# Listing twelve expert tiles at the tenth pair, and running the second FFN inside the second attention's block

## The edit

After ten pairs, 20 x 128 rows are placed, which make at least twelve full tiles. VectorE lists these twelve in 22 small operations, spread over the pairs that follow, which for that leave the loop; SyncE loads their rows then. The remaining 27 tiles are listed after the last pair. The FFN becomes a class whose methods are called inside the attention's block: the first tiles' work stands between the last pair's attention and routing. Its buffers lie in weights of the first FFN, its banks are those of the attention, the transposed hidden values have one bank in place of two, and the last pair has its own row and slot buffers. The filler matmuls at the end are gone.

```diff
+EARLY_STEPS = 4
+EARLY = EARLY_STEPS * TILES_STEP
+EARLY_PAIRS = 10
+LEFT = TILES - EARLY
...
             def _(sp):
-                sp.wait_ge(ends_ready, 5)
-                starts = row_starts(nc, k, mybir.EngineType.SP, 0)
+                sp.wait_ge(early_listed, EARLY_LISTED)
+                sp.wait_ge(scattered, 32 * EARLY_PAIRS)
+                for i in range(EARLY_STEPS):
+                    load_rows(nc, sp, k, i, k.early_landed)
+                sp.wait_ge(rows_listed, 1)
                 sp.wait_ge(scattered, 16 * B)
-                for v in range(TILES_STEP):
-                    load_row(sp, k, v, starts[v], k.first_rows[v])
+                for i in range(EARLY_STEPS, ffn.STEPS):
+                    load_rows(nc, sp, k, i, k.rows_landed[i % 2], i // 2 - 2)
...
             def _(dve):
-                with dve.Fori(1, PAIRS - 1) as i:
+                with dve.Fori(1, EARLY_PAIRS + 1) as i:
+                    for u in range(2):
+                        step(2 * i + u, u, i - 1)
+                for i in range(EARLY_PAIRS + 1, EARLY_PAIRS + 3):
+                    for u in range(2):
+                        step(2 * i + u, u, i - 1, listed=12 * (i - EARLY_PAIRS - 1) + 6 * u if i == EARLY_PAIRS + 1 or u == 0 else 18)
+                with dve.Fori(EARLY_PAIRS + 3, PAIRS - 1) as i:
...
                 for part in range(2):
                     chosen_out(j, part)
+                ffn.hidden(dve, 1, 0)
+                ffn.results(dve, 0, 1)
                 ranks_out(j)
                 for part in range(4):
                     put(j, part)
+                ffn.hidden(dve, 1, 1)
+                for part in range(3):
+                    list_left(part)
+                ffn.transposed_lo(dve, 2)
...
             def _(pool):
                 deviations(PAIRS - 1)
                 scatter(PAIRS - 1)
-                pool.wait_ge(scattered, 16 * B)
+                ffn.store_all(pool, out)
...
             def _(pe):
-                for u in range(2):
-                    step(B - 2 + u, u, PAIRS - 2, left=1 - u)
+                step(B - 2, 0, PAIRS - 2, left=1)
+                pe.wait_ge(early_listed, EARLY_LISTED)
+                ffn.read_experts(0, EARLY_STEPS)
+                pe.wait_ge(k.down_landed, 16 * len(CHUNKS))
+                step(B - 1, 1, PAIRS - 2, left=0)
+                ffn.first_products(pe, 0, 1)
                 for m in range(6, 8):
                     weigh(B - 1, 1, m)
-                keep_awake(nc, k, b_bank[0], 10)
-                pe.wait_ge(x_done, B + 2)
+                ffn.transpose(pe, 1)
+                ffn.transpose_hidden(pe, 0)
+                ffn.first_products(pe, 0, 2)
+                ffn.transpose_hidden(pe, 1)
+                pe.wait_ge(summed, 16 * B + 2)
+                ffn.second_product(pe, 0)
                 for v in range(2):
                     route_transpose(PAIRS - 1, v)
-                keep_awake(nc, k, b_bank[0], 2)
+                ffn.first_products(pe, 1, 0)
                 route_logits(PAIRS - 1)
-                keep_awake(nc, k, b_bank[0], 5)
+                ffn.transpose_hidden(pe, 2)
+                ffn.transpose(pe, 2)
+                ffn.second_product(pe, 1)
+                ffn.first_products(pe, 1, 1)
                 route_ranks(PAIRS - 1)
-                keep_awake(nc, k, b_bank[0], 4)
-                pe.wait_ge(slots_ready, PAIRS)
-                keep_awake(nc, k, b_bank[0], 15)
-                pe.wait_ge(ends_ready, 5)
-                pe.wait_ge(scattered, 16 * B)
-                keep_awake(nc, k, b_bank[0], 12)
...
+                for i in range(2, EARLY_STEPS):
+                    ffn.tensor_step(pe, i)
+                pe.wait_ge(codes_listed, 1)
+                ffn.read_experts(EARLY_STEPS, ffn.STEPS)
+                for i in range(EARLY_STEPS, ffn.STEPS + 1):
+                    ffn.tensor_step(pe, i)
```

More of the change, by code:

```diff
@@ L996, in _, with __init__, part, banks @@
                         last.then_inc(back_done, 1)
-def second_attention(nc, k):
+class SecondFfn:
+    U = TILES_STEP
+    STEPS = TILES // TILES_STEP
+    RESULTS = 3
+    def __init__(self, nc, ctx, k):
+        self.nc, self.k = nc, k
+        U = self.U
+        self.WIDE = len(CHUNKS) * P
+        first = k.w2[:, :, :, :].rearrange("p e c n -> p (e c n)")
+        second = k.w1[:, 4:8, :].rearrange("p e n -> p (e n)")
+        at = 0
+        def part(width):
+            nonlocal at
+            at += width
+            return first[:, at - width:at]
+        self.hn = part(U * P).rearrange("p (v n) -> p v n", v=U)
+        self.T_hi, self.T_lo = (part(U * P).bitcast(F16).rearrange("p (b n) -> p b n", b=2) for _ in range(2))
+        self.silu, self.hid = (part(2 * I1).rearrange("p (b n) -> p b n", b=2) for _ in range(2))
+        self.hidT = part(2 * self.WIDE).rearrange("p (b n) -> p b n", b=2)
+        self.rows_last = part(2 * ROW).rearrange("p (v n) -> p v n", v=2)
+        self.result = second[:, 0:self.RESULTS * U * P].rearrange("p (b v n) -> p b v n", b=self.RESULTS, v=U)
+        self.taker = ctx.enter_context(nc.sbuf_tensor("f1_taker", [P, 2], F32))
+        self.token = ctx.enter_context(nc.sbuf_tensor("f1_token", [P, self.RESULTS, U], mybir.dt.uint32))
+        names = ("taker_ready hn_ready T_moved T_hi_ready T_lo_ready gate_done up_done "
+                 "silu_ready hid_ready hidT_moved hidT_ready down_done token_ready result_ready stored_0 stored_1 stored_2").split()
+        (self.taker_ready, self.hn_ready, self.T_moved, self.T_hi_ready, self.T_lo_ready, self.gate_done, self.up_done,
+         self.silu_ready, self.hid_ready, self.hidT_moved, self.hidT_ready, self.down_done, self.token_ready, self.result_ready,
+         *self.stored) = (ctx.enter_context(nc.semaphore("f1_" + name)) for name in names)
+        self.experts = {}
+    def banks(self, t, out, gate, up, hT):
+        self.t_bank, self.out_bank, self.gate_bank, self.up_bank, self.hT_bank = t, out, gate, up, hT
+    def row(self, n, first=0, end=P):
+        return self.k.x_sb[:, n, first:end]
+    def transposed_lo(self, dve, i):
+        U, p = self.U, i % 2
+        dve.wait_ge(self.T_hi_ready, U * i + U)
+        self.nc.vector.tensor_tensor(self.T_lo[:, p, :], self.t_bank[:, 0:U * P], self.T_hi[:, p, :], ALU.subtract).then_inc(self.T_lo_ready, U)
+    def hidden(self, dve, i, v):
+        n = self.U * i + v
+        w = n % 2
+        dve.wait_ge(self.up_done, n + 1)
+        dve.wait_ge(self.silu_ready, n + 1)
+        self.nc.vector.tensor_tensor(self.hid[:, w, :], self.up_bank[w][:, 0:I1], self.silu[:, w, :], ALU.mult).then_inc(self.hid_ready, 1)
+    def results(self, dve, i, v):
+        nc, U, p = self.nc, self.U, i % self.RESULTS
+        n = U * i + v
+        if v == 0:
+            if i >= self.RESULTS:
+                dve.wait_ge(self.stored[p], 16 * U * (i // self.RESULTS))
+            nc.vector.tensor_copy(self.token[:, p, :], self.k.x_sb[:, n:n + U, TOKEN]).then_inc(self.token_ready, 1)
+        dve.wait_ge(self.down_done, n + 1)
+        nc.vector.scalar_tensor_tensor(out=self.result[:, p, v, :], in0=self.out_bank[:, 0:P], scalar=self.k.tg[:, 3:4],
+                                       in1=self.row(n), op0=ALU.mult, op1=ALU.add).then_inc(self.result_ready, 1)
+    def vector_step(self, dve, i):
+        for v in range(self.U):
+            if i < self.STEPS:
+                self.hidden(dve, i, v)
+            if v == 1 and i + 1 < self.STEPS:
+                self.transposed_lo(dve, i + 1)
+            if v < 2:
+                self.results(dve, i - 1, v + 1)
+            elif i < self.STEPS:
+                self.results(dve, i, 0)
+    def store_all(self, pool, out):
+        nc, U = self.nc, self.U
+        nc.gpsimd.memset(self.taker[:, :], 0.0).then_inc(self.taker_ready, 1)
+        last_row = pool.to_reg(B * P - 1)
+        for i in range(self.STEPS):
+            p = i % self.RESULTS
+            pool.wait_ge(self.token_ready, i + 1)
+            for v in range(U):
+                pool.wait_ge(self.result_ready, U * i + v + 1)
+                if v == 0:
+                    pool.wait_ge(self.taker_ready, i + 1)
+                    nc.gpsimd.tensor_tensor(self.taker[:, 1:2], self.taker[:, 0:1], self.taker[:, 0:1], ALU.add).then_inc(self.taker_ready, 1)
+                nc.gpsimd.indirect_dma_start(out, bass.IndirectOffsetOnAxis(self.token[:, p, v:v + 1], 0), self.result[:, p, v, :], None,
+                                             bounds_check=last_row, oob_is_err=False).then_inc(self.stored[p], 16)
+        for p in range(self.RESULTS):
+            pool.wait_ge(self.stored[p], 16 * U * len(range(p, self.STEPS, self.RESULTS)))
+    def normalised(self, act, i, v):
+        n = self.U * i + v
+        if i < EARLY_STEPS:
+            act.wait_ge(self.k.early_landed, 16 * EARLY)
+        else:
+            act.wait_ge(self.k.rows_landed[i % 2], 16 * self.U * (i // 2 - 1))
```

(288 more changed lines are left out.)

284 lines of the change are left out of this document (45 added, 239 removed).

## The computation

```python
x = x + jnp.tanh(g_xattn[1]) * _L1_xattn_ref(_layernorm(x), ctx_1024, ...)
x = x + jnp.tanh(g_ffn[1]) * _L1_ffn_ref(_layernorm(x), ...)

def _L1_ffn_ref(hidden_states, router_w, gate_w, up_w, down_w):
    routing_indices = jnp.argmax(jnp.einsum('sbh,eh->sbe', hidden_states, router_w), axis=-1)
    for e in range(E):
        xe = jnp.where((routing_indices == e)[..., None], hidden_states, 0.0)
        g, u = (jnp.einsum('sbh,ih->sbi', xe, w[e]) for w in (gate_w, up_w))
        ye = jnp.einsum('sbi,hi->sbh', jax.nn.silu(g) * u, down_w[e])
        out = out + jnp.where((routing_indices == e)[..., None], ye, 0.0)
```

## Where the time went without the edit

| | before |
|---|---|
| time, median of 3 | 801.58 us (800.24 to 802.79) |
| the profiled execution's own time | 803.54 us |
| its span in the trace | 801.8 us |
| TensorE busy, share of the span | 767.4 us, 96% |
| VectorE busy | 617.0 us, 77% |
| ScalarE busy | 547.5 us, 68% |
| GpSimd busy | 462.7 us, 58% |
| mean granted clock of TensorE | 0.978 |

### One profiled run, no edit

How to read it: one execution, slowest core, us unless ns; L and a number is a source line. 1 busy time by engine, 2 the same in 40 slices (tenths; PEclk the granted TensorE clock), 3 DMA queues, 4 the chain that set the end, 5 groups by cost and what they waited for, 6 DMA issues and landing times. The chain is left out here.

```text
span 801.8 us, 30260 instructions
## 1 busy us (share of the span) xinstructions
PE 767.4 (96%) x10576; PEld 633.5 (79%) x10581; DVE 617.0 (77%) x2395; ACT 547.5 (68%) x1107; POOL 462.7 (58%) x868
## 2 busy tenths in 40 slices
PE   5899999998999989999999999999999999879996
PEld 2688888876888868888888888888888888548885
DVE  5799999998677767788888888888888888634553
ACT  2588888886455558777777777777777777237773
POOL 4455777781122256577676776776767766215554
PEclk8599999999999999999999999999999999999998
DMA  8804999800200000000000000000000000023110
GB/s 250 284 3 140 278 250 240 194 2 4 72 1 0 0 1 3 2 8 7 7 0 7 7 7 7 0 7 7 7 7 0 7 7 8 8 62 98 39 33 19
DMA packets 56321, 41.69 MB, mean 52 GB/s; under 512 B 3930, under 2 KB 51812, under 8 KB 56017
## 3 DMA queue, kind: packets, MB, share of 16 engines
q1 hardware_dynamic: 52416, 36.32, 17.3%
q0 software_dynamic: 2272, 4.27, 1.6%
q10 hardware_dynamic: 1584, 0.47, 0.4%
HBM read 18.07 MB, written 23.44 MB: 52 GB/s over the span
## 5 line engine op out<-in xcount | busy, mean ns | idle before, releaser
L1685 PE MATMUL l_pv<-l_Z,l_probs 128*128 128x129 f32 x1024 | 164.3, 284 | 3.0 <-ACT l_probs L1513 1.4
L1685 PEld LDWEIGHTS l_pv<-l_Z,l_probs 128*128 128x128 f32 x1024 | 138.3, 191 | 22.9 <-issue 5.2
L1446 POOL TENSOR_TENSOR l_qk_lo<-w,l_qk_hi 128x512 f16<-128x512 f32 x128 | 144.4, 1159 | 1.9 <-ACT l_qk_hi L1527 1.3
L1169 DVE SCALAR_TENSOR_TENSOR x_sb<-l_pv,l_inv,x_sb 128x128 f32 (+1 forms) x256 | 89.7, 351 | 33.7 <-DVE l_inv L1156 6.5
L1513 ACT ACTIVATE l_probs<-l_b 128x512 f32<-128x512 f32 x128 | 72.7, 595 | 56.2 <-PE l_b L1651 56.2
L52 PE MATMUL l_tz<-M,cT 128*128 128x512 f16 x384 | 104.8, 382 | 0.5 <-ACT l_Z L1518 0.3
L1503 ACT ACTIVATE w<-l_qk_bank 128x512 f32<-128x512 f32 x124 | 74.0, 597 | 42.0 <-PE l_qk_bank L52 40.3
L502 DVE TENSOR_REDUCE n_shared<-fold_bank 128x4 f32<-128x512 f32 x128 | 87.0, 680 | 11.8 <-PE fold_bank L739 9.2
L1146 DVE TENSOR_REDUCE l_neg_max<-l_a 128x4 f32<-128x512 f32 x128 | 83.3, 682 | 3.0 <-PE l_a L1629 2.5
L1507 ACT ACTIVATE l_qk_hi<-w 128x512 f16<-128x512 f32 x124 | 77.4, 624 | 1.0
L1518 ACT ACTIVATE l_Z<-l_tz 128x512 f32<-128x512 f32 x124 | 74.2, 599 | 4.4 <-PE l_tz L52 0.9
(11 more groups left out here) (292 smaller groups left out, 2288.6 us busy)
## 6 DMA issues: line engine op xcount, KB each, us to landing
expert_rows<-empty_row SPq DMA_DIRECT2D x8, 2178.0 KB, 23.9
x_sb<-expert_rows SPq DMA_DIRECT2D x36, 66.0 KB, 2.6
w<-in_L_ffn_w SPq DMA_DIRECT2D x1, 2048.0 KB, 9.5
x_sb<-in_x SPq DMA_DIRECT2D x3, 512.0 KB, 6.8
ctx_sb<-in_ctx SPq DMA_DIRECT2D x3, 512.0 KB, 7.8
w_raw<-in_L_ffn_gate_w SPq DMA_DIRECT2D x1, 1408.0 KB, 10.0
w_raw<-in_L_ffn_up_w SPq DMA_DIRECT2D x1, 1408.0 KB, 11.5
downT<-in_L_ffn_down_w SPq DMA_DIRECT2D x2, 512.0 KB, 4.3
```

The lines of the kernel that those rows point to most:

```text
L1169: nc.vector.scalar_tensor_tensor(out=total, in0=O[:, h, 0:P], scalar=inv[:, j:j + 1], in1=total, op0=ALU.mult, op1=ALU.add).then_inc(summe ...
L1446: nc.gpsimd.tensor_tensor(qk_lo[:, w, m, Q * u:Q * u + Q].rearrange("p t n -> p (t n)"), qk[:, u, m, :], qk_hi[:, w, m, Q * u:Q * u + Q].r ...
L1685: last = nc.tensor.matmul(pv_bank[m % 2][:, h * (P + 1):(h + 1) * (P + 1)], probs[:, 2 * m + h, :], Z[:, w, 2 * m + h, :], start=True, sto ...
```

## Measured

New time over old: 0.9845, so faster.

The changed kernel takes 789.48 us (median of 4, 788.23 to 791.89) against 801.00 us of the kernel before beside it: ratio 0.9845, 95% interval 0.9821 to 0.9868, so by the ratio 12.4 us less (10.6 to 14.3); these two medians alone differ by 11.5 us. The time is 0.5 us above the upper end of the predicted range.

The account below looks back on a forecast made before the run. TensorE was taken as the bound: idle for 18.6 us before the experts, then expert-bound. 18.6 + 5.8 = 24.4 us, less 2, 2 and 1.5, gave 18.9 us of gain: 782.5 us, range 776 to 789.

Parts of the forecast that it names:

- the hole: TensorE between the attention's last matmuls (693.9 us) and first expert product (712.57): 18.6 us, claimed to be covered by twelve early tiles.
- The block boundary goes: Between the attention's block and the FFN's block: claimed to go too, with no cost set against it.
- The listing costs 1.5 us: VectorE, pairs 11 and 12: 22 listing operations at 0.16 us add 3.5 us, of which 1.5 us reach TensorE.
- 5.8 us of pipeline start come on top: First to last tile's product: 77.6 us pass where 38 tiles need 71.8; the 5.8 us difference counted as gain.
- 2 us of routing and 2 us of stalls: Routing matmuls still on TensorE, about 2 us; routing chain queued behind expert work on two in-order engines, 2 us.
- One bank for the transposed hidden values costs nothing: In the expert tiles: the single bank's copy is done well inside one tile's 1.89 us, so no cost.
- The way to a slower kernel: Thirteenth tile waits for late rows as long as the first did; listing adds 3.5 us: about 805 us; slower 0.05.

## Looking back

### Why the forecast had the way right and the gain too large

Forecast were 18.9 us of gain (782.5 us; from 801.58 the sum gives 782.7); measured are 12.4 us (789.5 us). The main cause of the gain was forecast and is shown: twelve tiles fill the hole in which TensorE waited for the last rows. With the same kernel made to wait for those rows before its first tile, the time was 807.0 us, 17.8 us more than the changed kernel's 789.2 us in the same comparison; about 2.6 us of that, by estimate, is matmuls at half clock, behind 3.15 us in which TensorE had no work. In the traces, the thirteenth tile starts 18.3 us earlier against the attention's end. What is missing lies mainly outside the hole.

- **The block boundary goes: the step that failed.** The forecast took the boundary between the two blocks as gone and put nothing against it. In the hole stood GpSimd's drain at the end of the attention's block, 2.68 us for 32 indirect DMAs, but beside the loads of the first rows, so that it cost hardly anything. With one block those DMAs are left to the drain at the very end, where nothing stands beside it: 5.87 us for 71 DMAs, where the FFN's block had 3.23 us for 39. That gives back 2.6 us. With 28 of the DMAs drained early, in GpSimd's idle time, the last drain fell to 3.56 us; the kernel took 786.6 us, which is less than 789.2 but within the noise.
- **The listing costs 1.5 us: probably too small.** Put alone into the kernel before, with the pairs unrolled for it, it cost 3.0 us (1.6 to 4.2), of which 2.1 us stand in the trace as missing TensorE work; two traces of the changed kernel miss 1.3 and 2.0 us. The price of an operation was the slip: the forecast took 0.16 us each from a row measured while GpSimd did no long operation, 3.5 us in all. In the loop the 22 took 7.6 us together. The next rows show it: VectorE's timeline of the changed kernel, and GpSimd's over the same stretch.

```profile
579.11 0.97 DVE L1496 TENSOR_SCALAR l_skip<-l_upto 1x8 f32<-1x8 f32 x1
```

```profile
577.78 3.39 POOL L1794 TENSOR_TENSOR l_qk_lo<-w,l_qk_hi 128x512 f16<-128x512 f32 x3
```

  Eight numbers take 0.97 us and end at 580.08; the second of GpSimd's three subtractions, taken singly, ends at 580.06. VectorE stood until GpSimd was through. So it is with each of the nine listing operations of over 0.3 us: they end 0.02 to 0.12 us after an operation of GpSimd that had begun before them. The other 13 took 0.14 to 0.24 us, one of them a reduction that ran within such a subtraction, so not every operation is held. The Trainium skill, page "SBUF — State Buffer", section "SBUF: two separate sides", says that the two engines share a pair of ports, and that an operation of GpSimd, or one of VectorE that is of a kind to need the pair, holds it to its end while the other is blocked. The trace agrees: these nine end within 0.12 us of GpSimd's.
- **5.8 us of pipeline start come on top: too large.** The price of a tile was read from the last two, 1.89 us, where no next step is transposed any more. In the middle of the kernel before, a step of three tiles takes 738.32 - 732.31 = 6.01 us. So 38 tiles need 12 x 6.01 + 2 x 1.89 = 75.9 of the 77.6 us, and the start cost 1.7 us.
- **2 us of routing and 2 us of stalls: right in sum only.** The routing's matmuls cost TensorE about 0.9 us, and its new waits up to the thirteenth tile are 1.18 + 0.16 + 1.29 + 0.16 + 0.49 = 3.3 us.
- **Not seen: room within the last attention step.** There, two tiles' products and the transposes of one step stand, 2.2 us of work, and yet TensorE's first matmul behind the attention starts only 0.1 us later than before, at 694.06 us and not at 693.95. That gave 2.1 us.
- **One bank for the transposed hidden values costs nothing: right.** The last 26 tiles take 771.98 - 720.05 = 51.9 us after, and 790.19 - 738.32 = 51.9 us before.

The sum by what was measured: 18.6 + 1.7 + 2.1 - 0.9 - 3.3 = 18.2 us in the hole, less 2.6 us for the drain and 1.3 to 3.0 us for the listing, gives 12.6 to 14.3 us; measured were 12.4 us (10.6 to 14.3). The way to a slower kernel, a chain of late rows as long as the hole was, did not come: ScalarE norms the first late rows at 716.71 us without a wait for them. How many early tiles would have been enough was not tried.

### What to carry to other kernels

Before you count a wait as removable, ask of each part of it whether it goes or moves; what an engine has to settle at the end of a block moves to the next end, and there it may stand alone. Read the beat of a pipeline from its middle, over a whole step, and the price of a small operation from a stretch where its neighbour is as busy as it will be. A drain of GpSimd put where that engine idles takes a part of the last one off the end, here 2.3 of 5.87 us.

### What the runs showed of the hardware

A drain of GpSimd takes time for each indirect DMA issued since the last drain, though all of them have landed: 2.68 us for 32, 3.23 for 39, 3.56 for 43, 5.87 for 71, or 83 to 84 ns each. The one of 28 took 2.67 us, 95 ns each, with an operation of GpSimd still running in its first 0.29 us. Two drains with no such DMA before them ended 0.07 us after the operation that was running. Elementwise operations of VectorE on 8 numbers took from 0.15 to 0.97 us; the long ones ended with an operation of GpSimd. After 3.15 us without work TensorE ran at half clock, 1.2 GHz, for 6.8 us, the idle end of that stretch counted in.
